# An attention block with a ternary feed-forward network: new order within a tile, a tile-outer second layer, and a later place for the last token tile's work

### What does this kernel compute?

```python
x = layernorm(x + softmax(causal((x@Wq) @ (x@Wk).T / 32)) @ (x@Wv))
def act_quant(x):                       # per token
    scale = 127 / clip(max(abs(x)), 1e-5)
    return clip(round(x*scale), -128, 127) / scale
def weight_quant(w):                    # one scale per matrix
    scale = 1 / clip(mean(abs(w)), 1e-5)
    return clip(round(w*scale), -1, 1) / scale
h = act_quant(x) @ weight_quant(w1).T   # 1024 -> 4096
h = silu(depthwise_conv1d(h) + b)       # 3 taps along the tokens
y = layernorm(x + act_quant(h) @ weight_quant(w2).T)
```

### Which lines change?

In the attention stage the two query units go ahead of the product and the value units behind it, for every tile alike. In the second layer a part does its first token tile over all four chunks and then the second tile, each with a semaphore of its own. The last token tile's statistics go from step 1 of the layers to step 25, its normalization to steps 26 and 27, its quantization to step 28, its stores to step 29, and the transposition, copy and store of the last row of scales from steps 6 and 7 to steps 32 to 34; waits follow.

```diff
 def inner_units(t):
-    return values_of(t) if t % NTS else []
+    b = t // 2 + 1
+    return [("Q", b, 2 * (t % 2) + k) for k in range(2)] if 2 * b < NT else []
 
 def outer_units(t):
-    b = t // 2 + 1
     means = [("S", s[1], 0) for s in weight_steps()[t - 1] if s[0] == "mean"] if t else []
-    return (([] if t % NTS else values_of(t))
-            + ([("Q", b, 2 * (t % 2) + k) for k in range(2)] if 2 * b < NT else []) + means
-            + ([("C", t // 4 - 1, 0)] if t % 4 == 2 and t >= 6 else []))
+    return (means + ([("C", t // 4 - 1, 0)] if t % 4 == 2 and t >= 6 else []) + values_of(t))
...
             for n in range(LAST):
-                if n == 1:
+                if n == 29:
                     store_x2(NT - 1)
-                if n == 7:
+                if n == 34:
                     store_scales(NU - 1)
...
-            for t in range(NT):
+            for t in range(NT - 1):
                 normal(t)
...
+                if n == 26:
+                    normal(NT - 1)
...
                 for c in range(2):
                     if c:
+                        if n == 33:
+                            w.wait_ge(S["aC"], 1)
...
                 if m == 0:
-                    w.wait_ge(S["aC"], 1)
+                    w.wait_ge(S["vL"], 5 * (NT - 1) + 2)
                     w.wait_ge(S["aX"], NP)
-                for c in range(4):
-                    k = 4 * c0 + c
-                    for q in range(2):
-                        if c0 == 0 and c == 0 and m:
-                            w.wait_ge(S["aYe"], 4 * u + 2 * half - 1 + q)
-                        tok = (2 * half + q) * 128
+                for q in range(2):
+                    if c0 == 0 and m:
+                        w.wait_ge(S["aYe"], 4 * u + 2 * half - 1 + q)
+                    tok = (2 * half + q) * 128
+                    for c in range(4):
+                        k = 4 * c0 + c
                         for h in range(2):
                             mm = e.matmul(
...
-                mm.then_inc(S["pF2"], 1)
+                    mm.then_inc(S["pF2" if q else "pF2a"], 1)
...
-                if n == 6:
-                    w.wait_ge(S["vL"], 5 * (NT - 1) + 2)
-                    c_unit(NU - 1, 4).then_inc(S["pC"], 1)
+                if n == 32:
+                    w.wait_ge(S["vE"], n)
+                    c_unit(NU - 1, 2 * ((n + 1) % 2) + 1).then_inc(S["pC"], 1)
...
                 if n == 1:
                     attention_out(NT - 1)
+                if n == 25:
+                    attention_stats(NT - 1)
+                if n == 28:
                     token_quant(NT - 1)
...
-                w.wait_ge(S["pF2"], NP * u + 8 * (q // 2 + 1))
+                w.wait_ge(S["pF2" if q % 2 else "pF2a"], NP * u + 8 * (q // 2 + 1))
...
-                if n == 1:
+                if n == 27:
                     x_norm(NT - 1)
...
-                if n == 6:
+                if n == 32:
                     w.wait_ge(S["pC"], 1)
-                    scales_row(NU - 1, 4).then_inc(S["aC"], 1)
+                    scales_row(NU - 1, 2 * ((n + 1) % 2) + 1).then_inc(S["aC"], 1)
```

More of the change, by code:

```diff
@@ L191, in build_program @@
     xb = at("xb", D, BF16, oD + 40960)
+    sxlast = at("sxlast", 128, F32, oB + 12288)
     colsum = at("colsum", 16, F32, oD + 47104)
@@ L229, in build_program @@
     stage_sems = (
-        "pM pRing pS pA pC pF1 pX pTm pBc pF2 "
+        "pM pRing pS pA pC pF1 pX pTm pBc pF2a pF2 "
         "vW vC vS vL vU vTern vMean vE vT vM vF vQ "
@@ L338, in store_scales @@
                 e.dma_start(d_sx[512 * u:512 * (u + 1)].rearrange("(q p) -> q p", p=128),
-                            sxrow[u % 2][0:4, :]).then_inc(slot("sxo", u)[0], 16)
+                            (sxrow[u % 2] if u < NU - 1 else sxlast)[0:4, :]).then_inc(slot("sxo", u)[0], 16)
             def load_tokens(u):
@@ L836, in attention_out, with attention_stats @@
                     x2b[k][:, :], bank(4, 2), linv[k], xres[t % 8][:, :], OP.mult, OP.add))
+            def attention_stats(t):
+                k = t % 2
+                v = 5 * t
                 w.wait_ge(S["vL"], v + 2)
@@ L878, in _ @@
                     attention_out(t - 1)
+                    attention_stats(t - 1)
                 for step in WSTEPS[t]:
@@ L915, in taps @@
                 if P == 11:
+                    w.wait_ge(*slot("sxo", NU - 3))
                     w.wait_ge(*slot("sxo", NU - 2))
-                    w.wait_ge(*slot("sxo", NU - 1))
                 for c in range(2):
@@ L1014, in scales_row @@
                     w.wait_ge(*slot("sxo", u - 2))
-                return e.copy(sxrow[u % 2][0:4, :], bank(b)[0:4, 0:128])
+                if u == NU - 1:
+                    w.wait_ge(*slot("xqo", NT - 2))
+                return e.copy((sxrow[u % 2] if u < NU - 1 else sxlast)[0:4, :],
+                              bank(b)[0:4, 0:128])
             def exponent(t):
@@ L1087, in scales_out @@
                 if u == 0:
-                    w.wait_ge(S["vU"], 6 * NT)
+                    w.wait_ge(S["vU"], 6 * (NT - 1))
                     w.wait_ge(*slot("x2o", NT - 2))
@@ L1104, in y_out @@
                     w.wait_ge(S["gM"], 2 * (yt - 4) + 2)
-                elif yt == 0:
+                elif yt == 1:
+                    w.wait_ge(S["vU"], 6 * NT)
+                elif yt == 2:
+                    w.wait_ge(*slot("xqo", NT - 1))
+                    w.wait_ge(*slot("sxo", NU - 1))
+                elif yt == 3:
                     w.wait_ge(*slot("x2o", NT - 1))
-                    w.wait_ge(*slot("xqo", NT - 2))
-                    w.wait_ge(*slot("xqo", NT - 1))
                 e.activation(ob[k][:, :], bank(4 + 2 * (q % 2), 2), AF.Copy,
```

### What did one profiled run look like?

How to read it: one execution, slowest core, us unless ns; L and a number is a source line. 1 busy time by engine, 2 the same in 40 slices (tenths; PEclk the granted TensorE clock), 3 DMA queues, 4 the chain that set the end, 5 groups by cost and what they waited for, 6 DMA issues and landing times.

```text
span 2895.2 us, 45323 instructions; the slowest of 8 cores (2889.4 to 2895.2 us)
## 1 busy us (share of the span) xinstructions
PE 2767.7 (96%) x14164; PEld 1364.1 (47%) x14164; DVE 2219.4 (77%) x2814; ACT 1476.6 (51%) x1861; POOL 855.4 (30%) x1244
## 2 busy tenths in 40 slices
PE   6999989999999987999999999999999999999997
PEld 3555555555555543444444444444444444444443
DVE  0654896565887479988988988988988988989870
ACT  2543323453233245566656656656655656666563
POOL 1000121000211012343443434434434434434421
PEclk9999999999999999999999999999999999999998
DMA  9895698596676422466465466556565564664546
GB/s 167 217 252 152 184 262 236 170 269 181 197 215 189 113 81 84 120 169 174 142 176 166 149 163 173 157 163 165 165 164 154 160 178 141 172 179 142 150 147 173
DMA packets 379598, 492.94 MB, mean 170 GB/s; under 512 B 221328, under 2 KB 223696, under 8 KB 371168
## 3 DMA queue, kind: packets, MB, share of 16 engines
q1 hardware_dynamic: 365696, 450.18, 53.4%
q0 software_dynamic: 13664, 39.85, 7.9%
HBM read 352.52 MB, written 92.31 MB: 154 GB/s over the span
## 4 chain that ended last, share of the span: by engine, by line
PE 79%; DVE 9%; issue 6%; ACT 2%; DMA 2%; POOL 0%; DVEq 0%; ACTq 0%; SPq 0%; POOLq 0%
PE ps L720 26%; PE ps L685 24%; PE ps L640 7%; PE ps L655 7%; PE ps L597 7%; PE ps L567 7%; DVE HI L961 2%; DVE H L926 2%; DVE hs L899 1%; DVE H L920 1%; DMA WkS<-wk 1%; ACT ob L1109 1%; DVE stage L804 1%; DMA stage<-w1t 1%; DVE stage L806 1%
## 5 line engine op out<-in xcount | busy, mean ns | idle before, releaser
L685 PE MATMUL ps<-XQ,w1r 128*128 128x512 bf16 x4096 | 931.9, 381 | 22.9 <-DVE hs L899 22.9
L720 PE MATMUL ps<-w2r,HQ 128*128 128x512 fp8e4 x4096 | 930.9, 380 | 13.5 <-ACT ob L1109 12.8
L1070 ACT ACTIVATE H<-H,convb,tapw 128x512 f32<-128x512 f32 x512 | 388.6, 806 | 599.7 <-DVE H L926 599.6
L685 PEld LDWEIGHTS ps<-XQ,w1r 128*128 128x128 fp8e4 x4096 | 401.1, 98 | 505.8 <-issue 34.0
L720 PEld LDWEIGHTS ps<-w2r,HQ 128*128 128x128 bf16 x4096 | 398.9, 98 | 503.9 <-issue 34.2
L899 DVE TENSOR_TENSOR hs<-ps,sxb 128x1024 f32<-128x1024 f32 x256 | 312.5, 1221 | 195.5 <-PE ps L685 193.3
L505 POOL COPY hs<-carry 128x4 f32<-128x4 f32 x256 | 206.8, 808 | 595.6 <-DVE H L926 545.3
L920 DVE SCALAR_TENSOR_TENSOR H<-hs,tapa 128x512 f32<-128x512 f32 x512 | 360.2, 745 | 0.1
L926 DVE SCALAR_TENSOR_TENSOR H<-hs,tapb,H 128x512 f32<-128x512 f32 x512 | 360.2, 744 | 0.0
L513 POOL COPY carry<-hs 128x4 f32<-128x4 f32 x192 | 223.5, 1164 | 300.1 <-DVE hs L899 299.6
L936 DVE TENSOR_TENSOR m<-m,mag 128x1024 f32<-128x1024 f32 x240 | 292.2, 1217 | 8.6 <-ACT mag L1081 8.3
(11 more groups left out here) (97 smaller groups left out, 2148.2 us busy)
## 6 DMA issues: line engine op xcount, KB each, us to landing
w2r<-w2q_s SPq DMA_DIRECT2D x256, 512.0 KB, 3.8
w1r<-w1q_s SPq DMA_DIRECT2D x256, 256.0 KB, 3.3
xres<-x SPq DMA_DIRECT2D x64, 512.0 KB, 4.8
x_s<-x2b SPq DMA_DIRECT2D x64, 512.0 KB, 4.0
stage<-w1t SPq DMA_DIRECT2D x32, 1024.0 KB, 9.8
stage<-w2t SPq DMA_DIRECT2D x32, 1024.0 KB, 6.8
ob<-x_s POOLq DMA_DIRECT2D x64, 512.0 KB, 7.3
y<-ob SPq DMA_DIRECT2D x64, 512.0 KB, 5.9
```

What stands on the lines that cost most here:

```text
L685: mm = e.matmul(bank(2 * half + c), w1r[n % 6][:, cd * 256 + c * 128:cd * 256 + (c + 1) * 128], XQ[u % 2][:, cd * 512:(cd + 1) * 512], sta ...
L720: mm = e.matmul(bank(4 + 2 * q + h), HQ[:, k * 512 + tok:k * 512 + tok + 128], w2r[m % 4][:, c * D + h * 512:c * D + (h + 1) * 512], start ...
L1070: e.activation(hslot(2 * P + c), hslot(2 * P + c), AF.Silu, bias=convb[:, ch:ch + 1], scale=tapw[:, ch:ch + 1]).then_inc(S["aSilu"], 1)
```

### How long did it take before?

| | |
|---|---|
| time, median of 3 runs | 2896.22 us (lowest 2895.41) |
| profiled execution, its own time | 2896.68 us |
| its span on the slowest core (all cores) | 2895.2 us (2889.4 to 2895.2) |
| granted TensorE clock, mean of each core | 0.990 to 0.992 |
| TensorE matmul (PE) busy | 2767.7 us, 96% |
| VectorE (DVE) busy | 2219.4 us, 77% |
| ScalarE (ACT) busy | 1476.6 us, 51% |
| GpSimd (POOL) busy | 855.4 us, 30% |
| chain of waits: share of PE, DVE | 79%, 9% |

### What happened to the run time?

The kernel now needs 1.6% less time.

The changed kernel takes 2849.34 us (median), against 2895.78 us before in the same rounds: a ratio of 0.9839, 95% interval 0.9827 to 0.9851, so 46.4 us or 1.6% less.

What follows compares the result with a forecast made beforehand. TensorE was taken to bound the kernel nearly throughout, busy for 96% of the span. The terms summed as 2896 - 28 - 12 - 3 = 2853 us, 1.5% faster, range 2838 to 2872 us.

Steps and rivals of the forecast that it cites:

- Order within a tile: Attention stage: queries moved ahead remove most of the scores' 30.2 us of waits, no equal wait appearing; 28 us off.
- The rival: Attention: values wait for query evictions on most of 64 tiles, about 0.9 us each; about 2905 us, no separate chance.
- Tile-outer second layer: Second layer: most of 12.8 us of output-bank waits goes, plus about 1 us at the kernel's end; 12 us off.
- Last token tile: Start of the layers: 8.05 us leaves VectorE's chain, some 5 us return as later waits; net 3 us off.
- the step that said where the gain is lost again: Layers, steps 25 to 28 or step 33: work moved onto late VectorE returns some 5 us as waits.
- the first term: Attention stage: 28 us off by moving queries ahead of the product and values.
- the others: Second layer done tile-outer, 12 us off; last token tile's work moved later in the layers, 3 us net off.

### Why the time came out where it was forecast, and which steps of the forecast missed

The kernel got 46.4 us faster (2895.78 to 2849.34 us, ratio 0.9839, interval 0.9827 to 0.9851); 43 us less, 2853 us, had been forecast. The main cause is the order within a tile: it takes away 29.4 of the 30.2 us that the scores waited for the queries, and alone it took 26.6 us off the kernel. The tile-outer second layer brought 15.6 us on top of it (2869.16 to 2853.6 us), and the later place of the last token tile's work 4.3 us (2853.6 to 2849.34 us).

- **Order within a tile: 28 us forecast, 26.6 us measured.** The argument was that every second tile the scores wait about 0.9 us for ScalarE to evict the query unit just computed, and that nothing equal comes in its place. With the order alone, 30.2 us of such waits became 0.8 us. Something smaller did come in its place: the waits for a free bank between the two kinds of units changed sides and grew, from 8.4 to 11.5 us over the eight cores (queries for values) to 11.3 to 14.1 us (values for queries). That is about what is missing of the 29.4 us. The rival, that the values would wait on most tiles at 0.9 us each, is refuted: they wait 7 or 8 times. (Its price, a kernel of 2905 us, was not worked out: with 8 us gained at the start of the layers, 28 us on the scores and 10 us lost at the late scales, it needs about 39 waiting tiles; all 64 make about 2928 us.)
- **Tile-outer second layer: 12 us forecast, 15.6 us measured.** The mechanism was right. The term was too small, because it took the waits that the trace lists (12.8 us over 21) for all that the old order lost. In the middle of the layers 16 steps took 112.0 us before and take 111.38 us now, 0.62 us less where the trace lists one wait of 0.27 us; over 13 groups that is 8.0 us. The lines before show where the rest was:

```profile
1499.56 0.59 PE L720 MATMUL ps<-w2r,HQ 128*128 128x512 fp8e4 x2
1500.43 3.18 PE L720 MATMUL ps<-w2r,HQ 128*128 128x512 fp8e4 x14 [0.27 <-ACT ob L1109]
...
1555.24 3.84 PE L720 MATMUL ps<-w2r,HQ 128*128 128x512 fp8e4 x16
```

Two matmuls take 0.43 us at full pace; here the next one starts 0.87 us after them, 0.44 us late, and the part at 1555.24 us takes 0.22 us more than the usual 3.62 us with no wait listed. Another 6.1 us lie near the end, behind the point where the last group's hidden scales are handed out. There passes of the second layer alone follow each other, and the old order stalled TensorE twice to let output tiles out: the evictions came every 30.0 us and come every 27.6 us now, 4.8 us for the two passes. The remaining 1.3 us are near the 1 us that was forecast for the kernel's end. The stall at the end of the first pass was counted in; with the tile-outer layer alone it is still there with 1.96 us.

- **Last token tile: 3 us net forecast, 4.3 us measured, but the step that said where the gain is lost again failed.** It was argued that VectorE's chain at the start of the layers gets 8.05 us shorter, and that some 5 us come back around steps 25 to 28 or at step 33. The first part holds: the second layer starts 9.2 us earlier against the last tile's product. The second took the margin from the wrong reader. It looked at the eviction of the first layer, which finished 2.6 us before its bank was needed. What broke first was ScalarE's cast of the next-to-last hidden chunk of the first group for the second layer, which had only 0.47 us to spare; with the moved work ahead of it in VectorE's order, TensorE waited 6.67 us for it, and the 16 matmuls behind took 5.51 us instead of 3.62. No wait showed at step 33: the scales row was copied by 1192.31 us, while that step's second half could begin only about 1192.8 us. The return looks smaller in the sum because the 1.96 us stall at the end of the first pass shrank to 0.17 us; that TensorE, held up just before, gave ScalarE the time to evict fits the order of events, but was not tested.

That the return came out near 5 us is luck: it is made up of a longer wait at another reader, slow matmuls behind it and a stall that vanished, and none of the three was in that 5 us. The total also comes nearer because the errors partly cancel: the first term was 1.4 us too high, the others 3.6 and 1.3 us too low. And 4.3 us is the difference of the slowest cores; on the median core the stretch from the last tile's product to step 34 of the layers got 2.5 us shorter by the move (213.0 to 210.5 us).

Putting the quantization two steps later speaks for a return that belongs to the stretch and not to one badly placed instruction: on the slowest core the wait for the cast fell from 6.67 to 3.46 us, 3.60 us came up at the first output tiles, and that same stretch took 3.4 us longer (1.2 us on the median core). How the 6.67 us divide between the quantization, the statistics and ScalarE's normalization was not tried one by one.

### What carries over to other kernels?

Between producing a tile and reading it, put work that does not need it: a wait of 0.9 us on every second tile was worth 27 us, and a plain reordering removed it. When work is moved off a limiting engine's chain, the margin to check is that of every consumer at the new place, through the engines behind it (here VectorE, then ScalarE's in-order SiLU and cast), and the smallest one decides, not the one that is easiest to read. A list of waits is a lower bound for a stall: compare the period of the loop as well.

### What did the runs show of the hardware that was not expected?

A wait on TensorE can cost more than itself here, and on one core and not on the next. These are stretches of the changed kernel's slowest core (us from the start: length, busy time of PE, PEld, DVE, ACT, POOL, granted clock as a share, DMA share, GB/s), around the 6.67 us wait:

```profile
1150.00:1164.00 14.00, 13.90 (x66) 6.24 (x65) 12.56 (x18) 8.05 (x9) 4.08 (x7) 1.00 0.11 41
1164.00:1171.00 7.00, 0.55 (x3) 0.06 (x1) 7.00 (x8) 3.34 (x4) 1.30 (x2) 0.80 0.78 246
1171.20:1176.80 5.60, 5.52 (x17) 2.14 (x19) 5.60 (x7) 2.75 (x4) 2.54 (x2) 0.65 0.15 54
1176.80:1183.40 6.60, 6.60 (x31) 3.03 (x31) 6.60 (x9) 4.82 (x5) 2.02 (x3) 1.00 0.35 119
```

TensorE idles, and in the 5.6 us that follow the granted clock averages 0.65, that is, part of the stretch runs at 1.2 GHz instead of 2.4; then it is 1.00 again. The 16 matmuls took 1.9 us more than the usual 3.62 us. All eight cores show this behind that wait (5.51 to 6.68 us long): the 16 matmuls take 1.7 to 2.3 us longer.

Behind shorter waits it comes and goes. With the last tile's work put back in steps 1 to 7, the stall of 1.96 us at the end of the first pass cost 1.7 us more on core 7, and only itself on core 4 (waits in brackets):

```profile
1190.07 5.30 PE L719 MATMUL ps<-w2r,HQ 128*128 128x512 fp8e4 x16 [1.96 <-ACT ob L1108]
1187.65 3.61 PE L719 MATMUL ps<-w2r,HQ 128*128 128x512 fp8e4 x16 [1.96 <-ACT ob L1108]
```

In the attention stage of the changed kernel a wait of 2.44 us is followed by the usual time on six cores and by slow matmuls on two. With the quantization two steps later, the first of the two waits is followed by a slow stretch on all eight cores and the second, 3.59 to 3.86 us long, on six; so splitting one wait into two doubled that cost on most cores. Waits of about 0.74 us cost only themselves on every core that had one. What decides between two cores with the same wait is not shown, but the time of the slowest core counts it: differences of 2 us between kernels should be looked for on all cores.

At full clock 16 matmuls of 512 columns follow each other every 3.45 us, 215.7 ns each. The Trainium skill, "TensorE: Matmul & The Clock Gate", section "Wait — 56ns, not 53.3ns?", gives 215.7 ns from start to start for 512 columns at 2.4 GHz; the trace agrees.
